# An encoder stage with its feed-forward pair folded into one matrix, and other engine orders

**Profiler page.** The page is one execution under the profiler, slowest core; times in us unless marked ns, Lnnn a source line. Parts: engine busy times, 40 slices in busy tenths (PEclk is TensorE's granted clock), DMA queues, the critical chain, the costliest instruction groups (busy, mean ns, idle before and its releaser), DMA issues. The chain is left out here.

```text
span 1843.8 us, 35993 instructions
## 1 busy us (share of the span) xinstructions
PE 1440.3 (78%) x9830; PEld 792.2 (43%) x9830; DVE 1332.6 (72%) x2920; ACT 1022.7 (55%) x1952; POOL 691.2 (37%) x1118
## 2 busy tenths in 40 slices
PE   6497899999999999999657745999915452599991
PEld 2297133333333333333235534777712232477771
DVE  6501899999999999999223445977755878597774
ACT  3200488888888888888623343566634232256661
POOL 2401344444444444444001344056620044605663
PEclk8699699999999999999866666999957565699996
DMA  6973354455544555545442103177620000317764
GB/s 127 180 186 97 79 127 117 117 117 123 119 118 115 114 118 123 118 115 119 106 112 59 58 28 123 33 224 225 181 91 6 1 24 24 106 51 214 222 198 147
DMA packets 338475, 210.34 MB, mean 114 GB/s; under 512 B 124927, under 2 KB 294532, under 8 KB 338340
## 3 DMA queue, kind: packets, MB, share of 16 engines
q1 hardware_dynamic: 289616, 170.48, 36.3%
q0 software_dynamic: 34560, 31.84, 6.4%
q10 hardware_dynamic: 14212, 7.01, 1.3%
HBM read 129.97 MB, written 82.39 MB: 115 GB/s over the span
## 5 line engine op out<-in xcount | busy, mean ns | idle before, releaser
L774 DVE TENSOR_REDUCE at_qmax<-at_ps_s 128x1 f32<-128x512 f32 x1024 | 631.6, 682 | 57.7 <-PE at_ps_s L806 55.8
L747 ACT ACTIVATE at_probs<-at_ps_st 128x512 f32<-128x512 f32 x1024 | 572.9, 602 | 113.5 <-PE at_ps_st L821 101.3
L806 PE MATMUL at_ps_s<-at_ka,at_qa 56*128 56x512 bf16 x1024 | 344.8, 393 | 20.8 <-DMA at_ka<-s_k 16.3
L821 PE MATMUL at_ps_st<-at_qa,at_ka 59*128 59x512 bf16 x1024 | 338.6, 385 | 18.9 <-DMA at_qa<-at_mT 8.9
L827 PE MATMUL at_ps_o<-at_probs,at_va 128*9 128x256 f32 x4096 | 318.4, 383 | 17.6 <-ACT at_oT L758 9.2
L1456 POOL DMA_INDIRECT s_ys<-f_yt,f_slot_id x184 | 188.0, 1022 | 231.8 <-ACT f_yt L1477 188.5
L1486 ACT ACTIVATE f_h<-f_psH,f_bias 128x512 f32<-128x512 f32 x248 | 170.5, 688 | 167.3 <-PE f_psH L1633 163.1
L1109 POOL DMA_INDIRECT s_xs<-kp_f,kp_pos x104 | 116.9, 1124 | 278.9 <-DVE kp_pos L1098 163.7
L1583 DVE TENSOR_TENSOR f_hl<-f_h,f_hh 128x512 fp32r<-128x512 f32 x248 | 173.9, 701 | 8.5
L821 PEld LDWEIGHTS at_ps_st<-at_qa,at_ka 59*128 59x128 bf16 x1024 | 78.8, 93 | 227.2 <-issue 120.7
L688 POOL DMA_DIRECT2D at_ka<-s_k x256 | 146.3, 573 | 50.3 <-PE at_ps_st L821 29.5
(11 more groups left out here) (282 smaller groups left out, 2282.0 us busy)
## 6 DMA issues: line engine op xcount, KB each, us to landing
f_wt<-s_wsp SPq DMA_DIRECT2D x92, 512.0 KB, 4.3
s_xs<-at_blank SPq DMA_DIRECT2D x130, 262.0 KB, 4.8
at_qa<-s_q SPq DMA_DIRECT2D x128, 96.0 KB
at_ka<-s_k POOLq DMA_DIRECT2D x256, 48.0 KB, 3.2
f_xt<-s_xs SPq DMA_DIRECT2D x46, 262.0 KB, 3.9
s_wsp<-at_wsplit SPq DMA_DIRECT2D x64, 144.0 KB, 2.3
rb_window<-s_table SPq DMA_DIRECT2D x16, 516.0 KB, 4.3
at_wraw<-in_Wraw SPq DMA_DIRECT2D x64, 72.0 KB, 2.1
```

Of the source, the lines that this page charges most:

```text
L747: act.activation(probs[:, j // 2, ds(j % 2, 512)], ps_st[:, slot(p, j), :], ACT.Exp).then_inc(exp_done, 1)
L774: dve.tensor_reduce(qmax[:, b % 2, u // 2, u % 2:u % 2 + 1], ps_s[:, slot(b, u), :], AX_X, ALU.max).then_inc(max_done, 1)
L806: pe.matmul(ps_s[:, slot(b, u), :], qa[rows, b, ds(u // 2, P)], ka[rows, b, ds(u % 2, 512)], start=True, stop=True).then_inc(s_done, 1)
L821: pe.matmul(ps_st[:, slot(b, j), :], ka[rows, b, ds(j // 2, P)], qa[rows, b, ds(j % 2, 512)], start=True, stop=True).then_inc(st_done, 1)
```

**Starting point.**

- time, median of 3 runs: 1850.79 us (1846.52 to 1851.61)
- profiled execution, its own time: 1845.53 us, span 1843.8 us
- busy share of the span: PE 78%, VectorE 72%, ScalarE 55%, GpSimd 37%
- encoder, first load to first scales (916.45 to 940.40 us): 23.95 us, granted TensorE clock 0.64
- encoder, scales of round 0 to scales of round 7 (starts 940.19 and 1083.37 us): seven rounds
- encoder, one of them (1043.80 to 1063.70 us): 19.90 us: PE busy 14.14, VectorE 9.73, ScalarE 7.51, GpSimd 7.83; clock 0.67
- encoder, scales of rounds 8 and 9: start at 1099.01 and 1109.24 us
- first instruction of the experts stage: 1126.04 us
- WKV, a stretch of 67 us (1462 to 1529 us): VectorE busy 50.66, PE 39.29; clock 0.70

**Task.**

```python
att_out = att_out.reshape(d_batch, q_len, d) @ Wo.T + bo
att_block = layer_normalize(att_out + x)
ff = (att_block @ W1.T + b1) @ W2.T + b2
return layer_normalize(ff + att_block)
```

**Change tried.** W1 and W2 are merged on the chip into wm = W1^T W2^T + I, and b1 W2^T is added to the row b2, once at the start of the stage; so the pair and the residual become one product from blkT into psB, and psU, uT, y2 and their instructions are gone. The bias rows bo and b2 are split into three bf16 parts each (VectorE, then small DMAs that stack the parts on three partitions), and enter as one bf16 matmul with three contraction rows. Statistics and normalization of the pair's output read psB directly. The orders of PE, ScalarE and VectorE within a round change: the attention turn of group k+2 goes behind the projection of group k+1 on PE, ScalarE normalizes group k-1 ahead of the copy to blkT, and VectorE chooses experts after the scales. In the WKV stage PE projects batch b+1 ahead of the turns of batch b-1, and ScalarE evicts these projections ahead of the square root for batch b-1.

```diff
-        wo, w1, w2 = (sc.sb(n, [P, D]) for n in ("wo", "w1", "w2"))
+        wo, w1, w2, wm = (sc.sb(n, [P, D]) for n in ("wo", "w1", "w2", "wm"))
+        b1 = sc.sb("b1", [P, 1])
         rows = sc.sb("rows", [1, 2, GRP])
-        one = sc.sb("one", [1, P])
-        b1 = sc.sb("b1", [P, 1])
+        rest = sc.sb("rest", [1, 2, 2, GRP])
+        parts = sc.sb("parts", [1, 2, NPART, GRP], BF16)
+        stack = sc.sb("stack", [NPART, 2, GRP], BF16)
+        one = sc.sb("one", [NPART, P], BF16)
         tokens = sc.sb("tokens", [P, NT])
         sums = sc.sb("sums", [P, 3, GT, NG * (DH + 1)])
         rden = sc.sb("rden", [P, 2, GT, NG])
         rel = sc.sb("rel", [P, 3, GT, D])
         quot = sc.sb("quot", [P, 2, GT, D])
         xn = sc.sb("xn", [P, 3, GT, D])
-        attT, blkT, uT = (sc.sb(n, [P, 2, GRP]) for n in ("attT", "blkT", "uT"))
-        y1, blk, y2, enc = (sc.sb(n, [P, 2, GT, D]) for n in ("y1", "blk", "y2", "enc"))
-        psA, psO, psT, psU, psB = (sc.ps(n, [P, GRP]) for n in ("psA", "psO", "psT", "psU", "psB"))
+        attT, blkT = (sc.sb(n, [P, 2, GRP]) for n in ("attT", "blkT"))
+        y1, blk, enc = (sc.sb(n, [P, 2, GT, D]) for n in ("y1", "blk", "enc"))
+        psA, psO, psT, psB = (sc.ps(n, [P, GRP]) for n in ("psA", "psO", "psT", "psB"))
         front = Front(sc, kept, s["xs0"], scattered, 0, GT)
         lanes = Lanes(sc, LANES, kept.eps)
         w_in, bias_in, late_in, set_done = (sc.sem(n) for n in ("w_in", "bias_in", "late_in", "set_done"))
         shared_in, fixed_tags = sc.sem("shared_in"), sc.sem("fixed_tags")
+        part_steps, wm_mm, wm_done = (sc.sem(n) for n in ("part_steps", "wm_mm", "wm_done"))
+        stack_in = sc.sems("stack_in", 2)
         sums_in, rel_in, xn_in = (sc.sems(n, 3) for n in ("sums_in", "rel_in", "xn_in"))
+        x_in = sc.sems("x_in", NGRP)
         rden_done, quot_done = sc.sem("rden_done"), sc.sem("quot_done")
-        x_in = sc.sems("x_in", NGRP)
         TA, attT_done, o_mm, y1_done, blk_done, T2, blkT_done = (
             sc.sem(n) for n in ("TA", "attT_done", "o_mm", "y1_done", "blk_done", "T2", "blkT_done"))
-        u_mm, uT_done, f_mm, y2_done, enc_done, x1_done = (
-            sc.sem(n) for n in ("u_mm", "uT_done", "f_mm", "y2_done", "enc_done", "x1_done"))
+        f_mm, enc_done, x1_done = (sc.sem(n) for n in ("f_mm", "enc_done", "x1_done"))
         block = ctx.enter_context(nc.Block())
         wsp = s["wsp"].rearrange("p (k c) -> p k c", k=4)
+        PS = 5
...
         @block.sync
         def _(sp):
-            for n in range(NGRP):
+            def load(n):
                 at_least(sp, quot_done, n - 2)
                 sp.dma_start(sums[:, n % 3], group_rows(s["att"], n)).then_inc(sums_in[n % 3], 16)
                 at_least(sp, TA, n - 2)
@@ -1160,6 +1166,15 @@
                 at_least(sp, y1_done, n - 2)
                 sp.dma_start(xn[:, n % 3], group_rows(s["xn"], n)).then_inc(xn_in[n % 3], 16)
                 sp.dma_start(kept.x[:, n], group_rows(w["x"], n)).then_inc(x_in[n], 16)
+
+            load(0)
+            load(1)
+            for c in range(2):
+                sp.wait_ge(part_steps, PS * (c + 1))
+                for a in range(NPART):
+                    sp.dma_start(stack[a:a + 1, c], parts[:, c, a]).then_inc(stack_in[c], 16)
+            for n in range(2, NGRP):
+                load(n)
             sp.dma_start(kept.shared[:, :, :].bitcast(F32), wsp[:, :, NE * HID:]).then_inc(shared_in, 16)
             sp.wait_ge(shared_in, 16)
 
@@ -1169,17 +1184,17 @@
             pool.memset(kept.carry[:, 0], 0.0).then_inc(front.carry_done, 1)
             pool.memset(kept.fT[:, :, 0:1], 0.0).then_inc(set_done, 1)
             pool.memset(one[:, :], 1.0).then_inc(set_done, 1)
-            for n in range(NGRP - 1):
-                front.scatter(pool, n)
+            for n in range(NGRP):
+                if n not in LATE[0]:
+                    front.scatter(pool, n)
...
         @block.scalar
         def _(act):
-            for dst, name in ((kept.ident, "ident"), (wo, "WoT")):
-                act.dma_start(dst[:, :], w[name]).then_inc(w_in, 16)
             for c, name in enumerate(("bo", "b2")):
                 act.dma_start(rows[:, c], w[name]).then_inc(bias_in, 16)
-            for dst, name in ((w1, "W1T"), (w2, "W2T"), (b1, "b1"), (kept.wr, "Wr"), (kept.upper, "upper"),
-                              (kept.ones, "ones"), (tokens, "tokens")):
+            for dst, name in ((kept.ident, "ident"), (wo, "WoT"), (w1, "W1"), (w2, "W2T"), (b1, "b1")):
+                act.dma_start(dst[:, :], w[name]).then_inc(w_in, 16)
+            for dst, name in ((kept.wr, "Wr"), (kept.upper, "upper"), (kept.ones, "ones"), (tokens, "tokens")):
                 act.dma_start(dst[:, :], w[name]).then_inc(late_in, 16)
             act.dma_start(kept.iota[:, :], w["iota"].to_broadcast([P, NE])).then_inc(late_in, 16)
 
@@ -1189,58 +1204,73 @@
                 act.copy(attT[:, n % 2], psA[:, :]).then_inc(attT_done, 1)
 
             turned(0)
+            turned(1)
             act.wait_ge(set_done, 3)
-            act.wait_ge(late_in, 128)
+            act.wait_ge(late_in, 80)
             for k in range(NGRP + 3):
                 a, b, c = k, k - 1, k - 2
                 lo, hi = lanes_of(k)
-                if a + 1 < NGRP:
-                    turned(a + 1)
                 if c < NGRP:
                     plain = (lo, min(hi, 2 * GT), False)
                     lanes.deviation(act, k, [part for part in (plain, (2 * GT, hi, True)) if part[0] < part[1]])
                 if a < NGRP:
-                    at_least(act, y2_done, a - 1)
                     at_least(act, T2, a - 1)
                     lanes.apply(act, k, 0, y1[:, a % 2], blk[:, a % 2], blk_done)
+                if 0 <= b < NGRP:
+                    at_least(act, x1_done, b - 1)
+                    lanes.apply(act, k, GT, psB[:, :].rearrange("q (t d) -> q t d", t=GT), enc[:, b % 2], enc_done)
+                if a < NGRP:
+                    act.wait_ge(T2, a + 1)
+                    at_least(act, f_mm, a - 1)
+                    act.copy(blkT[:, a % 2], psT[:, :]).then_inc(blkT_done, 1)
                 if 0 <= c < NGRP:
                     lanes.apply(act, k, 2 * GT, kept.x[:, c], kept.f[:, c, :, 0:D], front.f_done)
-                if a < NGRP:
-                    act.wait_ge(T2, a + 1)
-                    at_least(act, u_mm, a - 1)
-                    act.copy(blkT[:, a % 2], psT[:, :]).then_inc(blkT_done, 1)
+                if a + 2 < NGRP:
+                    turned(a + 2)
                 if 0 <= c < NGRP:
                     front.keep_turned(act, c)
-                if a < NGRP:
-                    act.wait_ge(u_mm, a + 1)
-                    at_least(act, f_mm, a - 1)
-                    act.activation(uT[:, a % 2], psU[:, :], ACT.Identity, bias=b1[:, :]).then_inc(uT_done, 1)
-                if 0 <= b < NGRP:
-                    at_least(act, x1_done, b - 1)
-                    lanes.apply(act, k, GT, y2[:, b % 2], enc[:, b % 2], enc_done)
-                if 0 <= c < NGRP:
                     front.keep_logits(act, c)
 
         @block.vector
         def _(dve):
-            dve.wait_ge(late_in, 128)
+            def split_row(c):
+                base = PS * c
+                dve.tensor_copy(parts[:, c, 0], rows[:, c]).then_inc(part_steps, 1)
+                dve.wait_ge(part_steps, base + 1)
+                dve.tensor_tensor(rest[:, c, 0], rows[:, c], parts[:, c, 0], ALU.subtract).then_inc(part_steps, 1)
+                dve.wait_ge(part_steps, base + 2)
+                dve.tensor_copy(parts[:, c, 1], rest[:, c, 0]).then_inc(part_steps, 1)
+                dve.wait_ge(part_steps, base + 3)
+                dve.tensor_tensor(rest[:, c, 1], rest[:, c, 0], parts[:, c, 1], ALU.subtract).then_inc(part_steps, 1)
+                dve.wait_ge(part_steps, base + 4)
+                dve.tensor_copy(parts[:, c, 2], rest[:, c, 1]).then_inc(part_steps, 1)
+
+            def divide(n):
+                cells = sums[:, n % 3].rearrange("q t (g e) -> q t g e", e=DH + 1)
+                dve.wait_ge(sums_in[n % 3], 16 * (n // 3 + 1))
+                dve.reciprocal(rden[:, n % 2], cells[:, :, :, DH]).then_inc(rden_done, 1)
+                dve.wait_ge(rden_done, n + 1)
+                at_least(dve, TA, n - 1)
+                for t in range(GT):
+                    last = dve.tensor_tensor(quot[:, n % 2, t].rearrange("q (g d) -> q g d", d=DH), cells[:, t, :, 0:DH],
+                                             rden[:, n % 2, t].unsqueeze(2).to_broadcast([P, NG, DH]), ALU.mult)
+                last.then_inc(quot_done, 1)
+
+            dve.wait_ge(bias_in, 32)
+            split_row(0)
+            dve.wait_ge(wm_mm, 1)
+            dve.tensor_tensor(rows[:, 1].rearrange("o (t d) -> o t d", t=GT),
+                              psB[0:1, D:2 * D].unsqueeze(1).to_broadcast([1, GT, D]),
```

(89 more changed lines are left out.)

**Estimate beforehand.** The prediction took a serial chain in each encoder round as the bound, then ScalarE's queue; from 1851 us, 30 off for seven rounds, 1 off for the stage's start, 2 added for WKV: about 1822 us, range 1800 to 1838.

**Effect.** Faster: a run takes 3.2% less time than it did.

The kernel after takes 1791.53 us (median of 4 runs, 1790.4 to 1792.5) against 1851.2 us (1846.52 to 1852.56): the ratio is 0.9682, 95% interval 0.9663 to 0.97. The profiled executions differ by 53.0 us (spans 1843.8 and 1790.8 us); that of before was a quick one, 1845.53 us by its own time.

A forecast was written before the change was run, and what follows sets the result against it.

The forecast's parts named there:

- The serial chain bounds a round, and 8.3 us of it go: Encoder rounds: a serial chain, not an engine, sets their 19.9 us; the change takes 8.3 us off it, leaving 11.6.
- the 12.6 us for what is left: Encoder round: the 11.6 us of chain left, with about 1 us for ScalarE's normalization of group k-1.
- The added 1 us: Encoder round: ScalarE normalizes group k-1 ahead of the copy to blkT, about 1 us more on the chain.
- ScalarE's queue becomes the limit, with rounds of 16 us: Encoder rounds: square root behind copies of attention turn and logits; 16 us at clock near 0.6, seven rounds give 30 us.
- The two f32 bias passes count on the chain: Encoder round: bias ahead of W2, within 3.5 us with W1 product and eviction; bias ahead of projection, 1.9 us.
- The start of the stage wins 1 us: Encoder start: first scales no longer wait for the f32 bias, a gain of about 1 us.
- the tail is even: Encoder end: with a later choice of experts, no gain or loss.
- The WKV stage 1 to 3 us worse: WKV: VectorE's 6.87 us logits wait goes, but scales stall some 8 us in two batches; 1 to 3 us worse.
- second value: Encoder rounds: 13.5 us each instead of 16 if the granted clock rises from near 0.6.

**Why the prediction was right in direction and too small.**

The main cause of the 60 us is that a round of the encoder's pipeline fell from 20.45 to 13.27 us, seven times 7.2 us, or 50.3 of the 53.0 us by which the profiled spans differ. Three parts of the change carry it, and each was undone alone: with the old engine orders the encoder stage took 17.9 us more than the 156.9 us after, with the f32 bias passes 23.9 us more, with the two products, the eviction and the residual sum 22.0 us more (23.8 more in the seven rounds; its start was 3.6 us shorter, as nothing had to be merged there). The sum, 63.8 us, is above the 52.7 us that the stage gained, so the parts overlap: some of what each takes away is waited for anyway while another is in place.

**The serial chain bounds a round, and 8.3 us of it go: right, but the 12.6 us for what is left came out by luck.** The prediction took 3.5 us of W1 product, eviction and bias, 1.9 us of the second f32 bias pass, 2.2 us of choosing experts and 0.7 us of residual sum off a round of 19.9 us, and added 1 us for a normalization that now stands ahead of the copy to blkT. In one full round of each trace (from the scales at 1043.57 us before, at 1007.86 after) the way from that copy to the product fell from 4.55 to 0.69 us, the bias pass ahead of the projection from 1.92 to 0.53, and the way from VectorE's first sum to its last samples from 4.40 to 1.52: 8.1 us together. The added 1 us is not there. From the scales to the copy it is 3.38 us before and 3.19 after, since another normalization, that of group k-2, stood in the same place before. Instead the product itself took 2.01 us where it had taken 1.09, because it now ran at half clock, and the prediction had no term for that. The two errors cancel: rounds in which nothing but this chain sets the next scales took 12.1, 12.4 and 12.4 us. Only the last of these compares in full (19.96 us before), as the first two had no choosing of experts in either kernel.

**ScalarE's queue becomes the limit, with rounds of 16 us: the step that failed.** The limit is there, but the term was mis-sized. In the four rounds with all groups VectorE waits 1.7 to 2.4 us for the square root instead of 0.5, since this starts 1.2 us or more behind the variances (1019.65 to 1020.92 in one of them): ScalarE first has to copy the turned attention, the turned rows and the logits, which PE makes behind the projection. Such rounds take 13.8 to 14.4 us, not 16, and the other three have no such wait. The prediction gave two values, 16 us at a granted clock near 0.6 and 13.5 us at a higher one, and took the first for all seven rounds, about the mean clock of the old rounds (0.56 to 0.68). In the full rounds after the change the mean is 0.75 or 0.76. What counts is where in a round the clock is low, and that place moved: in the old round the turns ran at half clock (0.50 from 1054.50 to 1059.40 us). After the change the transposes, the product and the projection still run at half clock (0.50 from 1009.80 to 1016.20), but by the turns it is full (1.00 from 1016.40 to 1020.80). The eight turning matmuls take 1.95 us there, from 1016.63 to 1018.58, where they took 3.45 us in a round of the kernel before, nearly all at half clock; transposes and logits take 0.64 and 1.06 us instead of 1.11 and 1.88 at half clock, as the last rounds of either kernel have them. That is 2.8 us, and 13.75 + 2.8 = 16.6 us is about the round that was forecast. That this length counts in full was shown by doing the work twice: full rounds of 16.5 to 17.6 us, 1810.2 us in all. Why the clock has risen by the turns now and had not before was not settled. What rounds at half clock would really have taken was not run; that is worked out from these rows. The other side was shown less sharply: with the copy of the logits behind the next square root the seven rounds lose another 3.55 us, but the time, 1788.1 us, can't be told from 1791.5.

The Trainium skill, in "TensorE: Matmul & The Clock Gate", Part 1, tells of two states, 1.2 GHz as the default and 2.4 GHz once activity releases the throttle. The traces agree as to the two levels, 0.50 and 1.00 side by side in one round.

**The two f32 bias passes count on the chain: right, for a reason that the prediction did not give, and one of them sized too large.** With both back a round took 3.28 us more. The prediction took the pass ahead of the projection off whole, 1.9 us; the bf16 pass that replaces it still takes 0.53. The pass ahead of the merged product looks as if it could be done early, while PE idles; it can't, because its PSUM bank is read by ScalarE for the group before until 0.5 us ahead of the operand. At half clock the product then starts 1.5 us later, and the projection 1.5 us more.

**The start of the stage wins 1 us, the tail is even: both missed by little.** From the first memset to the first scales it is 23.7 us in both. The first variances are written 0.7 us earlier (21.1 instead of 21.9 us behind the memset), but the square root stands behind ScalarE's copy of group 1's attention turn and starts at 23.2 us instead of 23.3. The merge itself has a price here: with the two products kept the first scales came at 20.0 us, by one trace; the traces with the merge and an otherwise like start have 21.8 to 24.2. In the tail two short rounds save 8.1 us and the end gives 5.7 back. GpSimd's scatters take 1.28 us each, eight for a group, and now 24 of them run without a gap, from 1038.92 us to 1069.47, where before 16 did, behind a wait of 5.7 us for VectorE; so the experts stage begins 22.5 us behind the last scales instead of 16.8.

**The WKV stage 1 to 3 us worse: the swap of waits right, its sign wrong.** The prediction had a wait of 6.87 us for logits go and a stall of some 8 us for the square root come, in two batches. The logits waits were 7.36 and 6.87 us and went; the stalls came as 7.04 and 6.70 us. So the swap wins 0.5 us, and from the first scan of the first batch to the first of the last the stage takes 118.5 us instead of 119.1.

**What is left.** With its second value, rounds of 13.5 us, and the old rounds as they were (20.45 us) the prediction's own sum would have ended at about 1803 us, some 12 us above the measured median. Of these the rounds (13.27 us) make 1.6, the tail 2.4, and experts and WKV, which got 1.8 us quicker where 2 us slower were forecast, 3.8. The medians differ by 59.7 us where the profiles differ by 53.0, which is another 6.7; the profiled run of before was 5.7 us quicker than its median, that of after 1.0 us slower. The start of the stage and of the program, and the second experts stage, take 2.4 back.

**What to carry to other kernels.**

When a change shortens a serial round, list the paths that end it and cost each at both levels of the clock: the place of the low clock can move with the change (here the same turns took 3.45 us before and 1.95 after), and the mean of the old rounds hides that. Before a term is added for work that now stands on the chain, look whether other work of the same length stood there before. A bias pass, or any first write into an accumulation group, is on the chain as long as its PSUM bank is still being read, however early PE could issue it (1.5 us of a round here). Moving work behind the step that releases the next round pays (here 18 us), until the engine whose work was moved back becomes the limit itself, or one that had slack before, such as GpSimd with its scatters, ends the stage.

**What the runs showed of the hardware.**

The granted clock fell with PE at work: in the kernel before PE was busy in 3.60 of 3.60 us at 0.95, and 2 us later in 4.90 of 4.90 us at 0.50, with an f32 pass of one contraction row between. In the kernel after, PE was idle for 2.8 us, then busy for 6.24 of 6.40 us at 0.50, and the clock rose with it still at work. With the one-row f32 passes put back the clock still rose with the first of the turning matmuls (0.53 us, the next 0.39), so these passes alone don't hold it down; what does was not settled.

Reading statistics from PSUM cost VectorE almost nothing: 281 ns for a tile from psB, 276 or 277 ns from SBUF (medians of 32 tiles each). ScalarE was quicker from there: its normalization of a tile took 446 ns from PSUM and 478 ns from SBUF. The Trainium skill, in "VectorE: DVE Perf Modes", the section on the TRN2 errata, has a fixed part of 172 cycles for ScalarE from PSUM against 224 from SBUF, an estimated 43 ns by its 1.2 GHz, and for VectorE 120 against 58 cycles, an estimated 65 ns the other way by its 0.96 GHz. The first agrees in direction and about in size with the 32 ns here; the second does not show in these 4 or 5 ns, and the measurement decides.
